# Expert tokens sorted by indirect DMA in groups of 1024, with an order of work for each engine

## The edit

Tokens are no longer masked. In groups of 1024 (two chunks) each token gets a slot: its expert's first tile of 128 rows plus its rank there (`rk`; 15 tiles, 1920 slots cover any split). GpSimd scatters the scored tokens to those rows of an HBM buffer (`sc`, 8 indirect transfers), SyncE loads them back (`lx`), TensorE transposes them (`tx`); for each tile GpSimd gathers that tile's expert weights (`wg`, 128 rows of 768 floats, four buffers); gate, up and down run on 128 columns a tile (`ge`, `he`, `ye`, `ey`); the results are stored to HBM (`sy`), gathered by token (`yg`, 8 indirect transfers) and added to the shared expert's bank by a product with the identity (`cb`). The single list becomes one table of places per engine, repeated for the four groups with a stride of 200. Buffers of the recurrence's inputs and of `x1` are doubled. The roots of the three norms move from VectorE to GpSimd, and `wide` moves from VectorE to ScalarE.

```diff
-        ... one list, for p in range(-2, NC + 2): xe, gu, u, px, n1, n2, n3, mk, hm, dn, fp, wv, pm, step ...
+PLACES = {
+    "SP": """px 0 0 -125.753, ..., lx 0 0 241.918, sy 0 0 254.420, ... wt 0 2 704.729, n3c 1 0 732.129""",
+    "PE": """px 0 0 -31.490, ... rk 0 0 212.579, tx 0 0 238.802, ge 0 0 249.363, ... cb 0 0 384.980, ... n3c 1 0 679.322""",
+    "DVE": """step 0 0 -13.825, ... rk 0 0 216.680, he 0 0 253.708, ... fo 0 0 511.407, ... n3c 1 0 683.368, wt 0 4 713.704, ...""",
+    "ACT": """px 0 0 -15.132, step 0 0 -14.386, ... he 0 0 250.249, ... fp 0 0 416.386, ... wt 0 5 869.366""",
+    "POOL": """n1b 0 0 57.603, n1b 1 0 190.496, sc 0 0 202.667, wg 0 0 203.103, ... wg 0 14 351.451, yg 0 0 389.378,
+        n2b 0 0 401.505, wv 0 0 429.829, ... n3b 1 0 626.966""",
+}
+def chunk_order(engine):
+    at = []
+    for entry in PLACES[engine].split(","):
+        what, half, j, place = entry.split()
+        for g in range(GR):
+            if what != "wt" or g == GR - 1:
+                c = g if what in GROUPED else 0 if what == "wt" else 2 * g + int(half)
+                at.append((200 * g + float(place), what, c, int(j)))
+    for place, what, c, j in sorted(at):
+        yield what, c, j
...
-        pP, tg, hist = V(0), V(1), [V(2), V(3)]
-        x1, x2 = [V(4), V(5)], [V(6), V(7)]
+        pP, tg, hist = [V(0), flat(OT[:, 1, 0:4, :])], [V(1), flat(OT[:, 1, 4:8, :])], [V(2), V(3)]
+        x1, x2 = [V(4), V(5), V(8), V(9)], [V(6), V(7)]
...
 (TensorE)
-                elif what == "gu":
-                    for n in range(4):
-                        m = eng.matmul(pb[:, :], wa[:, w0:w0 + 128], xe[j % 2], start=(j == 0), stop=(j == E - 1))
...
-                elif what == "dn":
-                    for f, name in enumerate(("v_hm", "g_hm")):
-                        eng.matmul(bank[4][:, :], wa[:, w0:w0 + 128], hm[(2 * j + f) % 4], start=False, ...)
+                elif what == "ge":
+                    for n in range(2 * j, min(2 * j + 2, TL)):
+                        g = TL * c + n
+                        pe.wait_ge(f"d_w{g % 4}", 16 * (g // 4 + 1))
+                        for pb, w0 in ((pg, 0), (pu, 256)):
+                            for f in range(2):
+                                m = eng.matmul(pb[:, a:a + 128], wr[g % 4][:, w0 + 128 * f:w0 + 128 * f + 128],
+                                               hX[j // 2 % 2][:, 128 * (n % 4):128 * (n % 4) + 128], start=True, stop=True)
+                elif what == "ye":
+                    for n in range(2 * j, min(2 * j + 2, TL)):
+                        for f in range(2):
+                            m = eng.matmul(pb[:, ...], hf[j % 2][:, ...], wr[(TL * c + n) % 4][:, ...], start=(f == 0), stop=(f == 1))
+                        m.then_inc(s["p_ye"], 1)
...
 (GpSimd)
-                if what == "hm":
-                    eng.tensor_tensor(hm[(2 * j + 1) % 4], hf[1], masks[j], ALU.mult).then_inc(s["g_hm"], 1)
+                if what in ("n1b", "n2b", "n3b"):
+                    norm_root(int(what[1]), c)
+                elif what == "sc":
+                    for b in range(8):
+                        eng.indirect_dma_start(xsort_d[c], bass.IndirectOffsetOnAxis(ap=slot_i[:, b:b + 1], axis=0), XT[c % 2][:, b, :],
+                                               None).then_inc(s["d_sc"], 16)
+                elif what == "wg":
+                    po.wait_ge("p_ye", g - 3)
+                    eng.indirect_dma_start(wr[g % 4], None, we_d, bass.IndirectOffsetOnAxis(ap=wrow_i[:, j:j + 1], axis=0))...
+                elif what == "yg":
+                    po.wait_ge("d_ys", 64 * (c + 1))
+                    for b in range(8):
+                        eng.indirect_dma_start(YT[:, b, :], None, ysort_d[c],
+                                               bass.IndirectOffsetOnAxis(ap=slot_i[:, b:b + 1], axis=0))...
```

More of the change, by code:

```diff
@@ L61 @@
 KC, KC_N = columns([("ident", 128), ("center", 128), ("heads", 16), ("mean", 1), ("rank", 8), ("mask", 3 * 64)])
-WA, WA_N = columns([("ws", 128), ("wg", 128), ("router", 8), ("sg", 256), ("su", 256), ("sd", 256),
-                    ("eg", E * 256), ("eu", E * 256), ("ed", E * 256)])
+WA, WA_N = columns([("ws", 128), ("wg", 128), ("router", 8), ("sg", 256), ("su", 256), ("sd", 256), ("below", 128),
+                    ("row", 1), ("tiles", 15)])
+GR, TL, PR = NC // 2, 15, 8
+SLOTS = 128 * TL
@@ L64 @@
 WB, WB_N = columns([("wq", 128), ("wk", 128), ("ww", 128), ("wr", 128), ("wv", 8 * 128), ("wo", 128), ("perm", 8 * 128)])
 BA, BA_N = columns([("bs", 1), ("bg", 1), ("bq", 1), ("bk", 1), ("bw", 1), ("br", 1), ("bv", 8), ("bo", 1)])
[L68 to L111, removed]
@@ L180, in program @@
         ident = kc[:, KC["ident"]]
-        wa = big1
+        wa = big1[:, 0:WA_N]
+        wr = [big1[:, WA_N + 768 * i:WA_N + 768 * (i + 1)] for i in range(4)]
+        XS, Y = (big1[:, WA_N + 3072 + SLOTS * i:WA_N + 3072 + SLOTS * (i + 1)].rearrange("p (j c) -> p j c", c=C) for i in range(2))
+        rows_of = lambda d, g, q: d[g][512 * q:min(512 * q + 512, SLOTS), :].rearrange("(j p) c -> p j c", p=P)
         xin = [big0[:, 512 * i:512 * (i + 1)] for i in range(2)]
@@ L195, in program @@
         sqq, sqk = lnx[:, 2, :], lnx[:, 3, :]
-        masks = [flat(qT[:, i, 4 * j:4 * j + 4, :]) for i in range(2) for j in range(2)]
-        masks += [flat(ap[:, 4 * j:4 * j + 4, :]) for ap in (P2, OT[:, 1]) for j in range(2)]
-        xp = sq[:, 1, :]
+        XT, YT, hX = [qT[:, i, :, :] for i in range(2)], P2, [m1[:, 2, :], m1[:, 3, :]]
+        few = lambda a, n: sq[:, 1, a:a + n]
+        filled, over, place, tile = few(0, 8), few(8, 64).rearrange("p (e k) -> p e k", k=8), few(136, 64), few(208, TL)
+        upto = [few(72 + 16 * i, 16) for i in range(4)]
+        later = few(224, 7 * TL).rearrange("p (j e) -> p j e", e=7)
+        slot, slot_i, wrow_i = few(200, 8), few(336, 8).bitcast(I32), few(344, TL).bitcast(I32)
         hf = [x2s[:, :], xn[:, :]]
-        hm = [m1[:, 3, :], gg[:, 2, :], lnx[:, 4, :], m1[:, 2, :]]
-        ln_c = {1: S[:, 1, 512:1024], 2: lnx[:, 0, :], 3: lnx[:, 0, :]}
-        ln_s = {1: xf[:, :], 2: lnx[:, 1, :], 3: lnx[:, 1, :]}
+        ln_c = {1: S[:, 1, 512:1024], 2: lnx[:, 0, :], 3: lnx[:, 4, :]}
+        ln_s = {1: xf[:, :], 2: lnx[:, 1, :], 3: gg[:, 2, :]}
         wide = flat(m2[:, :, :])
@@ L237, in _ @@
                 eng.dma_start(stage[:, n, :], wqkv_d[0, :, 512 * TURN[n]:512 * TURN[n] + 512]).then_inc(s[f"d_st{n}"], 16)
-            for what, c, j in chunk_order():
+            q.wait_ge("v_half", 7)
+            for g in range(GR):
+                eng.dma_start(xsort_d[g].rearrange("(j p) c -> p j c", p=P), XS).then_inc(s["d_zero"], 16)
+            for what, c, j in chunk_order("SP"):
                 if what == "px" and c >= 2:
@@ L244, in _ @@
                     eng.dma_start(keep_d[:, c, :], Xr[:, c, :]).then_inc(s["d_keep"], 16)
+                elif what == "lx":
+                    q.wait_ge("d_sc", 128 * (c + 1))
+                    q.wait_ge("p_tx", 4 * c)
+                    for n in range(4):
+                        eng.dma_start(XS[:, 4 * n:min(4 * n + 4, TL), :], rows_of(xsort_d, c, n)).then_inc(s[f"d_xs{n}"], 16)
+                elif what == "sy":
+                    q.wait_ge("a_y", PR * c + 2 * j + 2)
+                    eng.dma_start(rows_of(ysort_d, c, j), Y[:, 4 * j:min(4 * j + 4, TL), :]).then_inc(s["d_ys"], 16)
                 elif what == "wt" and j < 4:
@@ L334, in norm @@
                     m.then_inc(s[f"p_n{k}b"], 1)
-                    vacant[7] = [(end, c + 1)]
+                    vacant[6] = [(end, c + 1)]
             pe.wait_ge("d_ws", 16)
-            for what, c, j in chunk_order():
+            for what, c, j in chunk_order("PE"):
                 if what == "px":
@@ L353, in _ @@
                     pe.wait_ge("v_x1", c + 1)
+                    pb = claim(6)
+                    for n in range(4):
+                        m = eng.matmul(pb[:, 8 * n:8 * n + 8], x1[c % 4][:, 128 * n:128 * n + 128], wa[:, WA["router"]], start=True, stop=True)
+                    m.then_inc(s["p_lg"], 1)
+                    vacant[6] = [("v_rt", 7 * c + 1)]
+                elif what == "xt":
+                    pe.wait_ge("v_x1", c + 1)
                     pb = claim(7)
                     for n in range(4):
-                        m = eng.matmul(pb[:, 8 * n:8 * n + 8], x1[c % 2][:, 128 * n:128 * n + 128], wa[:, WA["router"]], start=True, stop=True)
@@ L357, in _ @@
[L357 to L361, removed]
-                    for n in range(4):
[L363 to L372, removed]
+                        m = eng.transpose(pb[:, 128 * n:128 * n + 128], x1[c % 4][:, 128 * n:128 * n + 128], ident)
@@ new lines, in _ @@
+                    m.then_inc(s["p_xt"], 1)
+                    vacant[7] = [("v_xt", c + 1)]
+                elif what == "rk":
+                    pe.wait_ge("v_rt", 7 * (2 * c + 1) + 6)
```

(154 more changed lines are left out.)

257 lines of the change are left out of this document (153 added, 104 removed).

## What the kernel has to compute

```
state = tanh(p_t + state); out_t = sigmoid(gate_t) * state         # 256 steps, one after another
# mixture of experts, top 1 of E=8, H=128, F=256
shared_out = swiglu(x, shared_gate, shared_up, shared_down)
logits = x @ gate_w.T
top_id = argmax(logits); score = sigmoid(max(logits))
xs = x * score
for e in range(8):
    xe = where(top_id == e, xs, 0)
    acc += swiglu(xe, r_gate[e], r_up[e], r_down[e])
result = shared_out + acc
# then: attention without softmax over groups of 8 channels at each token (16 heads), a norm,
# and six layers of windowed attention (window 32) with a feed-forward
```

## Where the time went without the edit

| what | value |
|---|---|
| time, median of 3 | 3986.41 us |
| profiled execution, its own time | 3984.39 us |
| its span | 3982.6 us |
| TensorE busy | 3698.1 us (93%) |
| VectorE busy | 2933.1 us (74%) |
| GpSimd busy | 2734.3 us (69%) |
| ScalarE busy | 2368.4 us (59%) |
| granted TensorE clock, mean | 0.972 |
| DMA moved | 146.97 MB, 37 GB/s |

### Profiler output for the unedited kernel

The page is one execution under the profiler, slowest core; times in us unless marked ns, Lnnn a source line. Parts: engine busy times, 40 slices in busy tenths (PEclk is TensorE's granted clock), DMA queues, the critical chain, the costliest instruction groups (busy, mean ns, idle before and its releaser), DMA issues.

```text
span 3982.6 us, 149155 instructions
## 1 busy us (share of the span) xinstructions
PE 3698.1 (93%) x64720; PEld 2771.7 (70%) x64720; DVE 2933.1 (74%) x5190; ACT 2368.4 (59%) x4275; POOL 2734.3 (69%) x3122
## 2 busy tenths in 40 slices
PE   6889899869999899998999989999899998999996
PEld 3444444337888778887888877888778887788774
DVE  3566665558888778887788877888778887888762
ACT  3222221126777677776777766777667776777663
POOL 0222222259988788887888878888788887888771
PEclk9999999879999999999999999999999999999998
DMA  1000000011111111121211111111111111111110
GB/s 70 3 6 6 6 3 3 13 38 48 43 39 44 46 47 45 36 48 42 52 37 43 42 46 48 39 41 47 43 48 40 42 45 45 44 41 47 38 40 22
DMA packets 96269, 146.97 MB, mean 37 GB/s; under 512 B 27264, under 2 KB 35840, under 8 KB 95488
## 3 DMA queue, kind: packets, MB, share of 16 engines
q1 hardware_dynamic: 95616, 137.42, 13.8%
HBM read 32.46 MB, written 4.19 MB: 9 GB/s over the span
## 4 chain that ended last, share of the span: by engine, by line
PE 87%; DVE 4%; issue 3%; ACT 2%; POOL 2%; DMA 1%; SPq 0%; ACTq 0%; POOLq 0%; DVEq 0%
PE bank L452 22%; PE bank L524 10%; PE bank L535 9%; PE bank L497 7%; PE bank L385 6%; PE bank L462 5%; PE bank L472 4%; PE bank L508 4%; PE bank L598 3%; PE bank L576 3%; PE bank L587 3%; PE bank L400 2%; PE bank L484 2%; PE bank L427 1%; PE bank L432 1%
## 5 line engine op out<-in xcount | busy, mean ns | idle before, releaser
L452 PE MATMUL bank<-wqkv,xs 128*128 128x512 f32 x3456 | 1068.0, 425 | 19.6 <-DVE m L847 15.3
L1380 POOL TENSOR_TENSOR m<-m 128x512 f32<-128x512 f32 x576 | 729.3, 1287 | 29.6 <-DVE m L847 27.1
L452 PEld LDWEIGHTS bank<-wqkv,xs 128*128 128x128 f32 x3456 | 586.3, 192 | 147.6 <-issue 61.5
L1134 ACT ACTIVATE sq<-bank 128x512 f32<-128x512 f32 x768 | 459.2, 598 | 113.1 <-PE bank L452 68.4
L847 DVE TENSOR_TENSOR m<-bank,tab 128x512 f32<-128x512 f32 x768 | 523.0, 681 | 0.9 <-POOL m L1380 0.8
L858 DVE TENSOR_REDUCE ss<-sq 128x8 f32<-128x512 f32 x768 | 506.1, 676 | 0.0
L1388 POOL TENSOR_TENSOR S<-S,nw 128x1024 f32<-128x1024 f32 x192 | 383.4, 1997 | 162.7 <-DVE S L878 162.7
L1396 POOL TENSOR_TENSOR S<-S,rs 128x512 f32<-128x512 f32 x384 | 411.4, 1092 | 62.2 <-DVE rs L892 61.0
L845 DVE TENSOR_TENSOR m<-bank,tab 128x512 f32<-128x512 f32 x576 | 393.3, 683 | 64.2 <-ACT sq L1134 47.2
L524 PEld LDWEIGHTS bank<-P,big 64*64 64x64 f32 x24576 | 378.6, 135 | 83.3 <-issue 75.3
L524 PE MATMUL bank<-P,big 64*64 64x32 f32 x24576 | 401.3, 220 | 6.5 <-issue 5.6
(11 more groups left out here) (211 smaller groups left out, 6997.0 us busy)
## 6 DMA issues: line engine op xcount, KB each, us to landing
big<-vst SPq DMA_DIRECT2D x1536, 64.0 KB, 2.0
stage<-in_wqkv SPq DMA_DIRECT2D x36, 256.0 KB, 3.0
tab<-in_tab SPq DMA_DIRECT2D x48, 128.0 KB, 2.3
big<-in_wa SPq DMA_DIRECT2D x1, 3460.0 KB, 12.1
wo<-in_wo SPq DMA_DIRECT2D x6, 512.0 KB, 3.6
big<-in_x SPq DMA_DIRECT2D x8, 256.0 KB, 3.0
keep<-Xr SPq DMA_DIRECT2D x8, 256.0 KB, 2.0
stage<-keep SPq DMA_DIRECT2D x8, 256.0 KB, 3.0
```

What stands on the lines that cost most here:

```text
L452: m = eng.matmul(pb[:, :], xt[a], wqkv[:, z, 512 * part:512 * part + 512], start=(n == 0), stop=(n == 2))
L1134: eng.activation(sq[:, part % 2, :], bank[part % 2][:, :], ACT.Square, scale=1.0, bias=0.0).then_inc(s["a_sq"], 1)
L1380: eng.tensor_tensor(turned(g, part), turned(g, part), m2[:, part % 2, :], ALU.add).then_inc(s["g_add"], 1)
```

## A guess before measuring

The prediction took GpSimd (95 to 160 us a group) to set a 135 us period in the first part: 3 x 135 + 270 = 675 us against 840, so 3984 - 165 = 3820 us, between 3690 and 3970.

## Measured

Run time went down by 6.3%.

| | before | after |
|---|---|---|
| time, median | 3987.39 us (4 runs) | 3735.23 us (4 runs, 3732.04 to 3737.25) |
| ratio to before, 95% interval | | 0.9368 [0.9352, 0.9384] |
| span of the profiled execution | 3982.6 us | 3730.2 us |
| first part ends (first clearing of a big buffer) | 840 us | 589 us |
| TensorE busy in the first part | 713 us | 470 us |

The account below looks back on a forecast made before the run.

Parts of the forecast that it names:

- The removed work: First part, TensorE: dense gate, up (237.0 us) and down (138.2 us) go, 375 us in all; TensorE keeps about 440 us.
- the row that the forecast names for it: Profile rows cited for TensorE being the busiest engine of the first part, up to GpSimd's clearing of big buffers at 840 us.
- The tiles' products: First part, TensorE: 360 products of 128 columns, two instructions each at 0.123 us, replace the dense ones and cost about 90 us.
- the transposes, ranks and recombination: First part, TensorE: new work of the sorted tokens, estimated at 30 us more.
- TensorE stops being the limit: First part: TensorE keeps about 440 us of some 700 and no longer limits; GpSimd needs 95 to 160 us a group.
- the price for GpSimd: Per group: products of 24 us, 72 norm operations and 31 indirect transfers, together 95 to 160 us of GpSimd.
- The period of a group: First part, each group of two chunks: a period of 135 us, counted three times.
- 31 indirect transfers: GpSimd, per group: 1.5 to 3.5 us each, 45 to 110 us, estimated without any profile row.
- the 72 norm operations: GpSimd, per group: small norm operations that come from VectorE, included in the 95 to 160 us without a price of their own.
- VectorE, put at 95 us: First part, per group of two chunks: VectorE has some 95 us of work by the forecast's own count.
- The latency of one group: First part: the first or last group's own latency, from recurrence and routing to second attention and norms, put at 270 us.
- The other side: Rival: serial transfers and interleaved fixed orders make a group take 210 us, ending at 4045 us; chance of slower 0.16.

## Review

### Why the prediction was right on direction and range, and where its reasons were not

The forecast was 3820 us, between 3690 and 3970. The kernel took 3735.23 us, inside the range and 85 us below the forecast; the gain is 252 us where 165 us had been forecast.

**What caused the gain.** The change lowered TensorE's busy time in the first part by 243 us (713 to 470 us) and kept the time in which TensorE is not busy where it was (127 to 119 us); together that is the 251 us by which the first part became shorter. Less work alone did not do it: with the old list and buffers, leaving out three quarters of the dense experts took 309 us of products off TensorE (by their times in the kernel before) and saved 131 us: the products that were left became slower, so that TensorE's busy time fell by 211 us only, and its idle time grew from 127 to 202 us. Nor did the sorted tokens and doubled buffers without an order of work for each engine: with VectorE, ScalarE and GpSimd in TensorE's order the kernel saved 131 us, and 44 us with one item in a worse place.

**The removed work.** That TensorE was the fullest engine of the first part was right, 713 of its 840 us, though the row that the forecast names for it shows only where the part ends. The removed work was put at 375 us of dense gate, up and down products, and 120 us were to be added, so that TensorE kept about 440 us. TensorE's total came to 470 us. The balance held, in part by luck, as its terms moved both ways. The change also removed 37.3 + 5.3 = 42.6 us of products that spread masks and scores over the partitions, which the forecast left out. The tiles' products took 99.1 us, where 90 us had been forecast, and the transposes, ranks and recombination 44 us, where it had been 30. The products that the change left alone took 32 us longer (295 to 327 us), at a mean granted clock of 0.91 and not 0.95.

**"TensorE stops being the limit" was wrong.** The forecast let GpSimd set the period of a group. In the second and third group TensorE is busy for 107 of 117 us, and the chain of waits there holds no GpSimd instruction; some 165 of its 234 us are TensorE's. Issuing each gate and up product a second time put 45 us on TensorE, 42 us on the first part and 49 us on the kernel. So the fullest engine after the change is the same one as before, with less to do. The forecast's own 440 us for TensorE are 110 us for each of the four groups, near the measured period; it was overruled by the price for GpSimd.

**The period of a group was the term that was mis-sized: 135 us forecast, 109 us measured in the mean** (94, 117 and 117 us). The forecast added GpSimd's work to 95 to 160 us a group, of which 45 to 110 us were 31 indirect transfers at 1.5 to 3.5 us; no row of the kernel before had one. They occupy GpSimd for 0.97 us each and 30 us a group, the 72 norm operations take 15 us a group where the forecast's sum leaves 26 us, and all of GpSimd's work is 263 us in the first part, 66 us a group. VectorE, put at 95 us by a count that names no row, is busy for 82 to 84 us of a middle group. What a transfer costs the engine that issues it is not the time until the data is there. In the first group the chain of waits has both: a gather occupies GpSimd for 0.94 to 1.03 us, and its weights are there 4.9 to 6.8 us after its start (each DMA piece below starts together with such an instruction). The columns are start, duration, work:

```profile
86.74 0.95 POOL big L1465
87.69 0.30 issue
88.00 6.84 DMA big<-in_we,sq
...
115.08 4.90 DMA big<-in_we,sq
120.03 4.68 PE bank L448 x24
```

The Trainium skill, page "Perfetto Trace Analysis", section "DMA Instruction — SWDGE (GPSIMD)", says that the profiler ends such an instruction when its descriptors have been written and not when the data has moved. The trace agrees: the instruction ends after about 1 us, and the weights are there 4.9 to 6.8 us after its start.

The period itself is read from the rank products, 14 of which stand in the chain once a group, in the kernel after: (397.27 - 69.41) / 3 = 109.3 us.

```profile
69.41 2.91 PE bank L427 x14
...
163.23 2.91 PE bank L427 x14
...
279.81 1.53 PE bank L427 x14
...
397.27 1.53 PE bank L427 x14
```

**The latency of one group** was put at 270 us. What stands outside the three periods is 69 us ahead of the first group's ranks and 192 us behind the last group's, 261 us. This came near, though the forecast gave no working for it. The sum 3 x 109.3 + 261 gives 589 us for the first part, where 675 us had been forecast; 77 of the 86 us between them are the period.

**The other side,** a group of 210 us because fixed orders hold one engine behind another, did not come, but it was a real risk: with the three engines in TensorE's order a group took 148 us in the mean, and 166 us with the hidden values late, as long as two chunks under the old list.

**GpSimd is not the limit, but it is close behind.** One more indirect transfer behind each gather put 78 us on GpSimd (59 us busy and 18 us of gaps), and the kernel took 52 us longer, though GpSimd had been busy for less than half of the first part; some 26 us fell into slack. Only then does GpSimd stand in the chain of the middle groups, with 13%. TensorE waited longer for its gathers (20.2 us, from 8.0) and for its attention products (8.9 us, from 1.2), and its granted clock fell from 0.91 to 0.89.

**The clock took part of what the weaker schedules saved.** The same 2004 TensorE instructions of the first part took 470 us at a mean granted clock of 0.91, 505 us at 0.85 and 524 us at 0.84, in the kernels with 119, 213 and 269 us in which TensorE was not busy. With two of eight experts left the clock was 0.83, where the kernel before had 0.95, and an attention product took 739 ns instead of 667. The two levels are 1.2 and 2.4 GHz, and a mean between them is a mixture. The Trainium skill, page "TensorE: Matmul & The Clock Gate", section "Part 1: The HAM clock gate", says that the gate follows how busy the engine has lately been. These rows agree.

**What stays open.** The orders of each engine were not run with the dense experts, so how much of the 252 us they would give alone is not shown. The doubling of the buffers was not run alone either. With two experts under the old list TensorE waited 55.3 us for the one input buffer of the recurrence and 18.4 us for the load of x, against 34.7 and 9.6 us in the kernel before. That speaks for counting the doubling among the causes, but it is a reading of waits and no experiment, and it accounts for 29 of the 75 us by which TensorE's idle time grew. Nor was the move of the norm roots to GpSimd undone, nor a common order searched as long as the separate ones, so another common order may do better than the two that were run.

### What to carry to other kernels

Work taken off the fullest engine is only paid out if that engine stays fed: read the time in which it is not busy beside its busy time, and see whether the list of work that was good for the old load lets it wait at new places. When every engine takes its work in a fixed order, the place of a single item can cost 80 us, and a delay on an engine that is half idle can cost two thirds of its length (52 of 78 us here), so a low busy share alone is no sign of slack. Look whether the engine stands in the chain of waits before calling it the limit, and set the forecast period of each engine beside the others: the largest counts only if its price is sound. Price an indirect transfer twice, once as the time of the issuing engine and once as the time until the data is there.

### What the runs showed of the hardware

An indirect transfer of 128 rows occupied GpSimd for 0.97 us in the mean, and back to back the next one started 1.24 to 1.30 us after it, whether a row had 512 bytes or 3 KB; in the first group's chain the gathered weights were there 4.9 to 6.8 us after the start of the instruction.

GpSimd's product of 128x512 took 1516 ns in the kernel before and 1290 ns in the changed one, where VectorE and GpSimd no longer multiply masks; with four and two of the eight dense experts left under the old list it took 1372 and 1302 ns. Why it was slower beside the masked products was not isolated.
